# A graph network on one core: the normalization of the edge-slot rows moves from a stage of its own kind into the gather stage behind it

## The chip, the cores and the metric

The kernel runs on one core of a Trainium2 chip. The metric is the device time of one execution in microseconds. The engines of a core are TensorE (PE), VectorE (DVE), ScalarE (ACT), GpSimd (POOL) and SyncE (SP), each with its own queue in strict order; they meet at semaphores.

## The reference

Four graph layers on 100,000 nodes of 96 channels and 50,000 edges, each followed by a residual add and a layer norm. The change touches the end of the third and the start of the fourth:

```python
# end of the third layer
h = (h - mean) * rsqrt(var + BN_EPS) * bn_gamma + bn_beta      # batch norm over nodes
x = _layernorm(x + relu(h))                                     # x3, the input of the fourth layer
# fourth layer, first of two convolutions
msg = relu(x[src] + e)                                          # e: an edge's features
agg = segment_sum(msg, dst)
h = relu(relu((x + agg) @ W00 + b00) @ W01 + b01)
```

## The kernel before

Rows of nodes live in DRAM tables. Beside the table of all nodes there is a second one of "slots": one row for each sorted edge, of which the last of each destination counts. Nodes that receive nothing are done by the "base" job (dense, all nodes); nodes that receive something are done again by the "ends" job from the slots. A job (a class derived from `Rows`) walks over batches of 8 x 128 rows: 98 batches for all nodes, 49 for the slots. The tiles have DEPTH 4 slots, and a batch is loaded LEAD = 2 batches ahead through SP's queue.

A stage is a `Phase`: its own buffers and semaphores, and a barrier of all engines at its end. `slot_rows` runs one or more jobs side by side. `edge_pass` runs a gather over all edges in 56 steps of 7 x 128 edges: GpSimd issues 7 indirect loads a step (L520), VectorE adds the edge features (`join`, L538), ScalarE takes the relu (L637), VectorE adds along the destination in a chain of 8 instructions (L586), ScalarE copies the sums out of PSUM (L1831), SP stores them. Jobs can be given to an `edge_pass` too. `share` deals a job's steps evenly over the stage's steps, and every engine runs, in each step, first its part of the gather, then all shares of the first job, then those of the second, in this order.

Two kinds of job matter here:

- `NormRows` makes x3 from the mid rows: multiply by the batch norm's factor, add its shift (L1669), relu and add x (L1673), then a layer norm: row sums (L1019), centre (L1021), ScalarE's square (L1060), sum of squares (L1027), ScalarE's root (L1066), reciprocal (L1036), scale. With `by_pool=True` (the base job, tag x, names `cheb_norm_x_...`) GpSimd does the first multiply (L1651), ScalarE the last scaling (L1053), and the shift stands in PSUM. Without it (the ends job, `cheb_norm_ends_...`) VectorE does the multiply (L1667) and the scaling (L1040) too. A batch takes two steps: the even one has the adds of batch i, centre of i-1 and scale of i-2, the odd one the sum of squares of i-1.
- `GineRows` does the two matmuls of the fourth layer, half a batch (4 x 128 rows) a step: TensorE turns the rows (L1135), someone copies the turned group out of PSUM (`copy`, ScalarE L1113 if `turned_by_act`, else VectorE L1115), TensorE makes the hidden product (L1231), ScalarE its relu (L1216), TensorE the second product (L1143), VectorE takes its relu (L1194). For conv in gine1 that is 196 half batches in 199 steps, 3 or 4 of them in each step of the gather. In step q TensorE turns q+2, makes the hidden product of q+1 and the product of q:

```python
self.turn(ph, pe, q + 2)
pe.wait_ge(self.sem(ph, "copied"), h + 1)          # h = q + 1
...
eng.wait_ge(self.sem(ph, "turned"), q + 1)         # in copy, called with q + 2
```

Turned, hidden and product have two PSUM banks each.

The stages around the change are cheb_norm (12068 to 13004 us of the profile), gine1 (13004 to 13530, one edge_pass with the conv job), gine1_slots (to 14020) and gine2 (14020 to 14562, one edge_pass with a normed base job of 98 half batches).

Of the kernel before, what the change touches and what calls it, by code (L numbers as in the profile page):

```python
# [5 lines left out]
P = 128  # L6
C = 96
# [14 lines left out]
ALU = mybir.AluOpType  # L22
# [249 lines left out]
class MapScatter:  # L272
# [8 lines left out]
    def buffers(self, ph):  # L281
        self.entry = ph.sbuf("entry", [P, self.k.T, 2])
# [569 lines left out]
class Rows:  # L852
# [216 lines left out]
    def vector_setup(self, ph, dve): pass  # L1069
    def vector(self, ph, dve, q): pass  # L1070
# [552 lines left out]
class NormRows(Rows):  # L1623
# [10 lines left out]
    def buffers(self, ph):  # L1634
        self.row_buffers(ph)
        self.mid = self.tiles["mid"][:, :, :, 0:C]
        if self.by_pool:
            self.shift = ph.psum(f"{self.tag}_shift", [P, 512])[:, 0:C]

    def wide(self, n):  # L1640
        return self.k.coefficients[:, n, :].unsqueeze(1).to_broadcast([P, self.GROUP, C])
# [10 lines left out]

    def vector_setup(self, ph, dve):
        self.norm_setup(ph, dve)
        if self.by_pool:
            self.own.step(self.nc.vector.tensor_copy(self.shift, self.k.coefficients[:, 1, :]))
            self.own.wait()

    def vector(self, ph, dve, q):
        nc, i = self.nc, q // 2  # L1660
        if q % 2 == 0 and 0 <= i < self.count:
            m = i % self.DEPTH
            shift = self.shift.unsqueeze(1).to_broadcast([P, self.GROUP, C]) if self.by_pool else self.wide(1)
            mid, rows = self.mid[:, m, :, :], self.rows[:, m, :, :]
            self.landed(ph, dve, i)
            if not self.by_pool:
                nc.vector.tensor_tensor(mid, mid, self.wide(0), ALU.mult).then_inc(self.sem(ph, "scaled"), 1)  # L1667
            dve.wait_ge(self.sem(ph, "scaled"), i + 1)
            nc.vector.tensor_tensor(mid, mid, shift, ALU.add).then_inc(self.sem(ph, "moved"), 1)  # L1669
            if i >= self.DEPTH:  # L1670
                self.left(ph, dve, i - self.DEPTH)
            dve.wait_ge(self.sem(ph, "moved"), i + 1)
            nc.vector.scalar_tensor_tensor(rows, mid, 0.0, self.tiles["x"][:, m, :, 0:C], ALU.max, ALU.add)\  # L1673
              .then_inc(self.sem(ph, "filled"), 1)
        self.vector_norm(ph, dve, q)
# [8 lines left out]
def share(job, step, steps):  # L1684

    n = len(job.steps)
    return job.steps[step * n // steps:(step + 1) * n // steps]
# [87 lines left out]
def slot_rows(nc, k, name, slots, beside=()):  # L1775

    jobs = (slots,) + tuple(beside)
    with Phase(nc, name, [n for job in jobs for n in job.SEMS]) as ph:  # L1780
        for job in jobs:
            job.buffers(ph)
        block = ph.block()
        steps = len(slots.steps)

        @block.sync
        def _(sp):
            for job in jobs:
                job.sync_setup(ph, sp)
            for b in range(steps):  # L1790
                for job in jobs:
                    for q in share(job, b, steps):
                        job.sync(ph, sp, q)
            for job in jobs:
                job.sync_end(ph, sp)

        @block.gpsimd
        def _(pool):
            slots.pool_run(ph, pool)

        run_jobs(block, ph, jobs, steps)
# [686 lines left out]
def graph_layers(nc, out, x, src, dst, edge_weight, W, b, slope, w2, b2, w3, b3, w4, b4, attn_w, attn_b,  # L2488
                 fus_w, fus_b, gamma, beta, W_l0, b_l0, W_l1, b_l1, W00, b00, W01, b01, W10, b10, W11, b11):
    with ExitStack() as stack:  # L2490
        k = Resident(nc, stack, x.shape[0], src.shape[0])
# [8 lines left out]
        x2, x2_slots, conv, conv_slots = x2_all[0:NP, :], x2_all[NP:NP + EP, :], conv_all[0:NP, :], conv_all[NP:NP + EP, :]  # L2500
# [3 lines left out]
        hop_sums, mid = table("hop_sums", NP, C), table("mid", NP, WIDE)  # L2504
        x3 = table("x3", NP, C)
        x1_slots, mid_slots = (table(n, EP, WIDE) for n in ("x1_slots", "mid_slots"))
# [25 lines left out]
        with nc.Fori(0, (K_HOPS - 4) // 2):  # L2532
# [4 lines left out]
        batches, slots = NP // (P * Rows.GROUP), (0, EP // (P * Rows.GROUP))  # L2537
# [9 lines left out]
                  jobs=(GcnRows(nc, k, "base", True, high, x1, *layer, x2, turned_by_act=True),))  # L2547
# [4 lines left out]
                                              turned_by_act=True))  # L2552
# [4 lines left out]
        def propagate(name, into, table, index, jobs):  # L2557
# [9 lines left out]
        slot_rows(nc, k, "cheb_slots", ChebRows(nc, k, "ends", False, slots, sources, mid_slots, gram=(total, False), turns=2,  # L2567
                                                scatter=(by_dst, mid, k.N - 1), copies=("act", "dve", "act", "dve")))
        batch_norm(nc, k, gamma, beta)
        first, second = (W00, b00, W01, b01), (W10, b10, W11, b11)  # L2570
        x3_slots, sums1, sums2 = hop_first, hop_b, cheb_a
        slot_rows(nc, k, "cheb_norm", NormRows(nc, k, "x3", True, (0, batches), x2, mid, x3, by_pool=True),
                  (NormRows(nc, k, "ends", False, slots, x2_slots, mid_slots, x3_slots),))
        edge_pass(nc, k, "gine1", by_dst, Store(nc, k, sums1), x3, by_dst.other, added=feats,
                  jobs=(GineRows(nc, k, "conv", True, (0, batches), x3, first, conv, turned_by_act=True),))
        slot_rows(nc, k, "gine1_slots", GineRows(nc, k, "ends", False, slots, x3_slots, first, conv_slots, sums=sums1,
                                                 banks=1),
                  (GineRows(nc, k, "base", True, low, conv, second, out, skip=x3, banks=1, turned_by_act=True),))
# [1 line left out]
                  jobs=(GineRows(nc, k, "base", True, high, conv, second, out, skip=x3, turned_by_act=True),))  # L2580
# [28 lines left out]
```

## Time and profile before

| | |
|---|---|
| time, median of 3 runs | 15152.2 us (15143.7 to 15158.4) |
| the profiled execution | 15158.4 us, span 15156.7 us |
| cheb_norm | 936 us, VectorE busy 857, DMA 191 GB/s |
| gine1 | 526 us, TensorE busy 473, VectorE 283, GpSimd 381 |
| busy over the span | TensorE 30%, VectorE 58%, ScalarE 24%, GpSimd 58% |

The profile is one execution; times in its rows are us from the start of the span unless marked ns. In the windows a row is a stretch: its borders, its length, then for PE, PE's weight loads, DVE, ACT and POOL the busy us and in brackets the instructions, then the granted TensorE clock as a share of 2.4 GHz, the mean busy share of the DMA engines and GB/s. A row of lines is: line, engine, operation, out<-in, shapes, count | busy us, mean ns | idle us of the engine just before, and what ended it. A row of a timeline is: start, length, engine, line, operation, out<-in, count, and in brackets the idle time before it with what ended it.

### The profile page before, as it was taken

The page shows a single profiled execution, that of the slowest core. Times are in us where ns is not written, and L with a number is a line of the kernel's source. Part 1 is how long each engine was busy: PE and PEld are TensorE (multiplying, and loading weights), DVE is VectorE, ACT ScalarE, POOL GpSimd, SP SyncE. Part 2 cuts the span into 40 slices and gives each one's busy share as a digit, 9 for nine tenths or more (in the row PEclk, how much of TensorE's full clock was granted, in tenths as well). Part 3 has the DMA queues.
Part 4 walks back from the last instruction along what each step waited for, and adds up shares of the span by engine and source line. Part 5 has one row for each costly group of instructions (what it writes and reads, how often), then busy time and mean ns, then how long its engine had stood idle before and what let it go on. Part 6 is the DMA issues. An engine that isn't in the chain of part 4 may idle for free. (4 is left out here: it accounts for less than half of the span.)

```text
span 15156.7 us, 99573 instructions
## 1 busy us (share of the span) xinstructions
PE 4571.5 (30%) x22709; PEld 3654.3 (24%) x22709; DVE 8857.6 (58%) x14029; ACT 3678.8 (24%) x9401; POOL 8719.5 (58%) x8770
## 2 busy tenths in 40 slices
PE   0000012000000002000034444767049700589776
PEld 0000011000000002000033334545038600466544
DVE  8860445444444445322776778767444599658765
ACT  0000011000000001000632431656113233554431
POOL 0667777777777777777057510777654422540767
PEclk9955555555555555555555555778579855799555
DMA  6200234433343334211754333444234455677753
GB/s 209 108 4 1 65 102 129 118 111 110 112 118 110 111 115 132 86 54 50 247 177 141 119 106 112 135 124 137 82 104 134 135 190 193 223 251 244 222 165 109
DMA packets 953792, 1967.49 MB, mean 130 GB/s; under 512 B 322912, under 2 KB 330957, under 8 KB 949616
## 3 DMA queue, kind: packets, MB, share of 16 engines
q1 hardware_dynamic: 674928, 1585.65, 30.7%
q0 software_dynamic: 278272, 375.46, 10.5%
q8 instruction: 187, 3.06, 0.1%
q14 instruction: 405, 3.32, 0.1%
HBM read 1192.75 MB, written 783.59 MB: 130 GB/s over the span
## 5 line engine op out<-in xcount | busy, mean ns | idle before, releaser
L724 POOL DMA_INDIRECT hop_odd_raw<-hop_table,i_hop x1176 | 1112.5, 946 | 394.2 <-issue 378.5
L724 POOL DMA_INDIRECT hop_even_raw<-hop_table,i_hop x1176 | 1112.4, 946 | 387.8 <-issue 351.9
L520 POOL DMA_INDIRECT cheb_raw<-x,i_near x392 | 447.7, 1142 | 654.1 <-POOLq L89 534.9
L520 POOL DMA_INDIRECT gine_raw<-conv,i_near x392 | 396.6, 1012 | 610.5 <-POOLq L89 491.2
L1730 POOL DMA_INDIRECT own_raw<-x,i_dst x392 | 386.8, 987 | 603.0 <-POOLq L89 483.8
L981 POOL DMA_INDIRECT mid<-cheb_slots_ends_rows,dst_end x392 | 384.0, 980 | 488.2 <-DVEq L1488 371.2
L1563 PE MATMUL cheb_slots_ends_product<-folded,b_slots_ends_turned_rows 97*128 97x292 f32 (+3 forms) x3136 | 658.1, 352 | 0.0
L1563 PE MATMUL cheb_base_product<-folded,cheb_base_turned_rows 97*128 97x292 f32 x1568 | 564.4, 516 | 184.4 <-ACT cheb_base_mixed L1517 184.4
L1651 POOL TENSOR_TENSOR cheb_norm_x_mid<-cheb_norm_x_mid,coefficients 128x768 f32<-128x768 f32 x98 | 190.7, 1947 | 721.4 <-DMA cheb_norm_x_mid<-mid 721.4
L748 DVE TENSOR_TENSOR hop_odd_rows<-hop_odd_raw,hop_odd_factors 128x672 f32<-128x672 f32 x168 | 144.9, 863 | 750.5 <-DMA hop_odd_raw<-hop_table,i_hop 750.5
L748 DVE TENSOR_TENSOR hop_even_rows<-hop_even_raw,hop_even_factors 128x672 f32<-128x672 f32 x168 | 144.9, 863 | 750.0 <-DMA hop_even_raw<-hop_table,i_hop 750.0
L1563 PEld LDWEIGHTS cheb_slots_ends_product<-folded,b_slots_ends_turned_rows 96*128 96x128 f32 (+1 forms) x3136 | 544.1, 190 | 89.9
L520 POOL DMA_INDIRECT gcn_raw<-x,dst_other x392 | 382.7, 976 | 248.6 <-ACT gcn_rows L641 125.9
L520 POOL DMA_INDIRECT cheb_raw<-cheb_table,i_cheb x392 | 446.6, 1139 | 129.4 <-issue 118.9
L981 POOL DMA_INDIRECT out_dram<-gine_slots_ends_rows,dst_end x392 | 426.0, 1087 | 159.1 <-issue 104.9
L520 POOL DMA_INDIRECT gine_raw<-x,dst_other x392 | 380.8, 971 | 157.0 <-issue 118.0
L292 POOL DMA_INDIRECT x_and_map<-sort_dst_entry,src_map_end x392 | 393.7, 1004 | 128.1 <-issue 127.2
L818 PE MATMUL hop_odd_rows<-hop_odd_chain,src_carries 128*128 128x96 f32 x6 | 2.1, 450 | 1541.8 <-DVE hop_odd_chain L794 1541.8
L818 PE MATMUL hop_even_rows<-hop_even_chain,src_carries 128*128 128x96 f32 x6 | 2.1, 449 | 1535.1 <-DVE hop_even_chain L794 1535.1
L826 ACT ACTIVATE hop_odd_keeps<-src_inner 128x672 f32<-128x672 f32 x168 | 127.7, 762 | 1362.2 <-DVE hop_odd_chain L794 1314.9
L826 ACT ACTIVATE hop_even_keeps<-src_inner 128x672 f32<-128x672 f32 x168 | 127.7, 762 | 1355.6 <-DVE hop_even_chain L794 1309.1
L292 POOL DMA_INDIRECT x_and_map<-map_dst_entry,dst_map_end x392 | 381.7, 974 | 128.0 <-issue 127.2
(553 smaller groups left out, 22140.6 us busy)
## 6 DMA issues: line engine op xcount, KB each, us to landing
hop_odd_res<-hop_table SPq DMA_DIRECT2D x168, 336.0 KB
hop_table<-hop_odd_sums SPq DMA_DIRECT2D x168, 336.0 KB
hop_even_res<-hop_table SPq DMA_DIRECT2D x168, 336.0 KB
hop_table<-hop_even_sums SPq DMA_DIRECT2D x168, 336.0 KB
start_x_x<-x_and_map SPq DMA_DIRECT2D x98, 400.0 KB, 3.6
x<-start_x_rows SPq DMA_DIRECT2D x98, 400.0 KB
cheb_base_term<-x SPq DMA_DIRECT2D x98, 400.0 KB
mid<-cheb_base_rows SPq DMA_DIRECT2D x98, 400.0 KB, 4.4
```

The source lines that it names most:

```text
L292: pool.indirect_dma_start(out=self.node_map, out_offset=bass.IndirectOffsetOnAxis(ap=side.map_end[:, t:t + 1], axis=0), in_=self.entry[:, ...
L520: pool.indirect_dma_start(out=raw_rows[:, b % RAW, g, :], out_offset=None, in_=table, in_offset=bass.IndirectOffsetOnAxis(ap=index[:, t:t ...
L724: pool.indirect_dma_start(out=raw_rows[:, b % RAW, g, :], out_offset=None, in_=table, in_offset=bass.IndirectOffsetOnAxis(ap=index[:, t:t ...
L748: nc.vector.tensor_tensor(by_channel(b).rearrange("p c t -> p t c"), raw[:, b % RAW, :, :], spread(weights[:, at], C), ALU.mult).then_inc( ...
L818: nc.tensor.matmul(carried, side.carries[:, :], chain[:, (batches - 1) % LINES, :, EDGE - 1], start=True, stop=True).then_inc(s["carried"], 1)
L826: nc.scalar.activation(keeps[:, b % LINES, :, :], side.inner[:, b * EDGE:(b + 1) * EDGE].unsqueeze(1).to_broadcast([P, C, EDGE]), ACT.Copy ...
L981: pool.indirect_dma_start(out=table, out_offset=bass.IndirectOffsetOnAxis(ap=side.end[:, t:t + 1], axis=0), in_=self.wide_rows[:, m, g, :] ...
L1563: ins = nc.tensor.matmul(into[:, start - self.low:], self.turned_rows[0:rows, q % 2, j, c, :], self.k.folded[0:rows, power, start:MIX], st ...
L1651: self.nc.gpsimd.tensor_tensor(mid, mid, self.wide(0), ALU.mult).then_inc(self.sem(ph, "scaled"), 1)
L1730: pool.indirect_dma_start(out=raw[:, b % RAW, g, :], out_offset=None, in_=table, in_offset=bass.IndirectOffsetOnAxis(ap=index[:, t:t + 1], ...
```

## The change

Three things. The ends job of `NormRows` leaves cheb_norm, where it ran beside the base job, and becomes a second job of gine1's `edge_pass` (its results are read only in the stages after). The conv job of gine1 loses `turned_by_act=True`, so its 196 copies of turned groups go from ScalarE to VectorE. And the shift of the base job is no longer copied into PSUM once; L1669 reads it from the coefficients in SBUF.

```diff
-        if self.by_pool:
-            self.shift = ph.psum(f"{self.tag}_shift", [P, 512])[:, 0:C]
...
-        if self.by_pool:
-            self.own.step(self.nc.vector.tensor_copy(self.shift, self.k.coefficients[:, 1, :]))
-            self.own.wait()
...
-            shift = self.shift.unsqueeze(1).to_broadcast([P, self.GROUP, C]) if self.by_pool else self.wide(1)
...
-            nc.vector.tensor_tensor(mid, mid, shift, ALU.add).then_inc(self.sem(ph, "moved"), 1)
+            nc.vector.tensor_tensor(mid, mid, self.wide(1), ALU.add).then_inc(self.sem(ph, "moved"), 1)
...
+        slot_rows(nc, k, "cheb_norm", NormRows(nc, k, "x3", True, (0, batches), x2, mid, x3, by_pool=True))
...
-        slot_rows(nc, k, "cheb_norm", NormRows(nc, k, "x3", True, (0, batches), x2, mid, x3, by_pool=True),
-                  (NormRows(nc, k, "ends", False, slots, x2_slots, mid_slots, x3_slots),))
         edge_pass(nc, k, "gine1", by_dst, Store(nc, k, sums1), x3, by_dst.other, added=feats,
-                  jobs=(GineRows(nc, k, "conv", True, (0, batches), x3, first, conv, turned_by_act=True),))
+                  jobs=(GineRows(nc, k, "conv", True, (0, batches), x3, first, conv),
+                        NormRows(nc, k, "x3", False, slots, x2_slots, mid_slots, x3_slots)))
```

After the change the ends job's tag is x3, as the base job's.

## Rows read from the trace of the kernel before

**Rows 1.** Windows of three stages, all engines; columns as told above.

```profile
12068.00:13004.00 936.00, 0.39 (x2) 0.00 (x0) 856.93 (x986) 363.02 (x1078) 191.86 (x100) 0.50 0.55 191
13004.00:13530.00 526.00, 473.46 (x2746) 353.85 (x2746) 283.31 (x700) 320.04 (x618) 380.85 (x392) 0.90 0.78 258
...
14020.00:14562.00 542.00, 416.63 (x1374) 283.13 (x1374) 419.40 (x850) 240.48 (x520) 398.21 (x393) 0.54 0.68 214
```

**Rows 2.** Lines of GpSimd in gine1: count, busy us, mean ns, idle before.

```profile
L520 POOL DMA_INDIRECT gine_raw<-x,dst_other x391 | 379.8, 971 | 119.3 <-issue 118.0 <-ACT gine_rows L637 1.2
```

**Rows 3.** Timeline, VectorE, a base batch alone: start us, length us, idle before.

```profile
12134.25 0.95 DVE L1669 TENSOR_TENSOR cheb_norm_x_mid<-cheb_norm_x_mid,cheb_norm_x_shift 128x768 f32<-128x768 f32 x1
...
12138.03 0.20 DVE L1036 RECIPROCAL cheb_norm_x_inverse<-cheb_norm_x_root 128x8 f32<-128x8 f32 x1
...
12139.02 0.95 DVE L1027 TENSOR_REDUCE cheb_norm_x_spread<-cheb_norm_x_square 128x8 f32<-128x768 f32 x1 [0.80 <-ACT cheb_norm_x_square L1060]
12139.89 0.95 DVE L1667 TENSOR_TENSOR cheb_norm_ends_mid<-cheb_norm_ends_mid,coefficients 128x768 f32<-128x768 f32 x1
```

**Rows 4.** Timeline, GpSimd's multiply beside a base batch, then one ends batch.

```profile
12302.31 0.94 DVE L1669 TENSOR_TENSOR cheb_norm_x_mid<-cheb_norm_x_mid,cheb_norm_x_shift 128x768 f32<-128x768 f32 x1
12302.86 1.81 POOL L1651 TENSOR_TENSOR cheb_norm_x_mid<-cheb_norm_x_mid,coefficients 128x768 f32<-128x768 f32 x1 [5.30 <-DMA cheb_norm_x_mid<-mid]
12303.36 2.13 DVE L1673 SCALAR_TENSOR_TENSOR cheb_norm_x_rows<-cheb_norm_x_mid,cheb_norm_x_x 128x768 f32<-128x768 f32 x1
...
12307.37 0.91 DVE L1667 TENSOR_TENSOR cheb_norm_ends_mid<-cheb_norm_ends_mid,coefficients 128x768 f32<-128x768 f32 x1
...
12313.21 0.94 DVE L1027 TENSOR_REDUCE cheb_norm_x_spread<-cheb_norm_x_square 128x8 f32<-128x768 f32 x1
```

**Rows 5.** Lines of VectorE in cheb_norm.

```profile
L1673 DVE SCALAR_TENSOR_TENSOR cheb_norm_x_rows<-cheb_norm_x_mid,cheb_norm_x_x 128x768 f32<-128x768 f32 x98 | 133.9, 1366 | 9.9
L1021 DVE SCALAR_TENSOR_TENSOR cheb_norm_x_rows<-cheb_norm_x_total,cheb_norm_x_rows 128x768 f32<-128x768 f32 x98 | 97.1, 991 | 3.3
...
L1669 DVE TENSOR_TENSOR cheb_norm_x_mid<-cheb_norm_x_mid,cheb_norm_x_shift 128x768 f32<-128x768 f32 x98 | 92.5, 944 | 6.4 <-POOL cheb_norm_x_mid L1651 6.4
...
L1021 DVE SCALAR_TENSOR_TENSOR cheb_norm_ends_rows<-cheb_norm_ends_total,cheb_norm_ends_rows 128x768 f32<-128x768 f32 x49 | 68.3, 1395 | 1.7
L1040 DVE TENSOR_TENSOR cheb_norm_ends_rows<-cheb_norm_ends_rows,cheb_norm_ends_inverse 128x768 f32<-128x768 f32 x49 | 59.4, 1213 | 1.7
```

**Rows 6.** Lines of GpSimd in cheb_norm.

```profile
L1651 POOL TENSOR_TENSOR cheb_norm_x_mid<-cheb_norm_x_mid,coefficients 128x768 f32<-128x768 f32 x98 | 190.7, 1947 | 721.4 <-DMA cheb_norm_x_mid<-mid 721.4
```

**Rows 7.** Timeline, VectorE in gine2: join, start of the chain, what follows it.

```profile
14421.10 0.85 DVE L538 TENSOR_TENSOR gine_raw<-gine_raw,gine_feats 128x672 f32<-128x672 f32 x1
...
14422.64 0.33 DVE L586 SCALAR_TENSOR_TENSOR gine_total<-gine_bridge,dst_joins,gine_rows 128x96 f32<-128x96 f32 x1 [0.69 <-ACT gine_rows L637]
...
14425.36 0.55 DVE L1197 SCALAR_TENSOR_TENSOR gine_base_rows<-gine_base_product,gine_base_skip 128x384 f32<-128x384 f32 x1
```

**Rows 8.** Lines of VectorE in gine1: the relu out of PSUM.

```profile
L1194 DVE TENSOR_SCALAR gine_conv_rows<-gine_conv_product 128x384 f32<-128x384 f32 x196 | 106.9, 553 | 177.1 <-PE gine_conv_product L1143 170.5 <-DVE gine_conv_rows L1194 5.4 <-issue 1.0
```

**Rows 9.** Lines of VectorE in gine1_slots: the copy of a turned group.

```profile
L1115 DVE COPY e_slots_ends_turned_rows<-gine_slots_ends_turned 96x512 f32<-96x512 f32 x98 | 66.6, 679 | 7.6 <-PE gine_slots_ends_turned L1135 7.4 <-DVE gine_slots_base_rows L1197 0.2
```

**Rows 10.** Timeline, TensorE in gine1, around a pause; between these rows only more matmuls.

```profile
13213.83 1.03 PE L1143 MATMUL gine_conv_product<-gine_conv_w,gine_conv_hidden_rows 97*128 97x96 f32 x8
...
13216.00 1.03 PE L1143 MATMUL gine_conv_product<-gine_conv_w,gine_conv_hidden_rows 97*128 97x96 f32 x8
13220.43 1.09 PE L1135 MATMUL gine_conv_turned<-ident,gine_conv_x 128*96 128x128 f32 x4 [3.40 <-DMA gine_conv_x<-x]
...
13223.02 1.86 PE L1143 MATMUL gine_conv_product<-gine_conv_w,gine_conv_hidden_rows 97*128 97x96 f32 x8
...
13227.23 1.86 PE L1143 MATMUL gine_conv_product<-gine_conv_w,gine_conv_hidden_rows 97*128 97x96 f32 x8
...
13231.44 1.49 PE L1143 MATMUL gine_conv_product<-gine_conv_w,gine_conv_hidden_rows 97*128 97x96 f32 x8
```

## The prediction

> **What bounds the kernel now.** The kernel is a line of stages closed by barriers, so I read it stage by stage. The page's list of costly groups gave the names, the timeline the borders; then came the windows of the stages that the diff touches, the lines of each engine in them, and stretches of timeline where a mean does not tell who waits. All other stages keep their instructions and data, and I count their change as nothing.
>
> In cheb_norm VectorE is busy 857 of 936 us and ScalarE 363 [rows 1]: VectorE sets the end. In gine1 VectorE is busy only 283 of 526 us, and TensorE 473 at a granted clock of 0.90 [rows 1]. GpSimd there works for 380 us and pauses 118 us between gathers with no releaser, so issuing gathers takes 380 + 118 = 498 us, and ScalarE makes them wait for 1.2 us [rows 2]: the gather sets the pace, 526 / 56 = 9.4 us a step, and TensorE is just behind it. So the change takes work from a stage bound by VectorE to one in which VectorE idles 243 us. The question is whether the work fits, and what waits for whom in there.
>
> **cheb_norm after.** It keeps the 98 base batches and loses the 49 ends batches. A base batch that meets nothing takes 12139.89 - 12134.25 = 5.64 us from the first of its six VectorE instructions to the next [rows 3]. In it are 0.80 us of waiting for ScalarE's square. An ends batch that stands in between covers that wait now; with all of them gone every batch pays it, and 5.64 has it in. 98 x 5.64 = 553 us, and 20 us before the first and after the last, about 9 and 11 in the timeline of now.
>
> Then what GpSimd's multiply costs VectorE. Across 12302.86 to 12304.67 GpSimd multiplies, and the L1673 that comes in that time lasts 2.13 us, ending about 0.8 us after the multiply [rows 4]; one alone takes 0.96. L1669, which takes its shift from PSUM, ran on beside the same multiply in 0.94 us [rows 4], and its mean is 944 ns [rows 5]. So the loss now is (1366 - 957) x 98 + (991 - 958) x 98 + (1395 - 958) x 49 + (1213 - 958) x 49 = 40 + 3 + 21 + 12 = 77 us [rows 5], 0.79 us for each of the 98 multiplies [rows 6]. After the change L1669 reads its shift from SBUF, as L1673 reads its second operand, and I expect it to meet the multiply too: a multiply that arrives within L1669 has to let it end and then holds back L1673 for nearly all of its 1.81 us. Bounds: nothing, if the loads land in free stretches, and 1.81 us a batch. I take 1.1, between the measured 0.79 and that upper end and nearer to the first: 108 us. Reading SBUF instead of PSUM itself costs 13 ns, 1 us in all. cheb_norm: 20 + 553 + 108 = 681 us, from 573 to 751; with 0.79 a batch it would be 650.
>
> The Trainium skill (SBUF — State Buffer, Who interferes with whom) says that a VectorE instruction with two SBUF inputs contends with a GpSimd instruction that reads SBUF, and one with at most one such input does not. By that rule L1669 joins the contenders through this change; the trace agrees, L1673 with a mean of 1366 ns against L1669's 944 [rows 5]. If the change left L1669 out of it, 0.79 a batch would stand.
>
> **gine1 after, VectorE's work.** Per step of the 56:
> - join and chain: 4.26 us from the join to the instruction behind the chain, of which 0.69 is a wait for ScalarE's relu of the gathered rows [rows 7]. It comes where the step before ended on a variance, because ScalarE's root, sums and relu then stand in line; where it ended on a scale, it is hidden. Half of the steps: 3.57 + 0.35 = 3.92.
> - the moved batch: 12313.21 - 12307.37 = 5.84 us for seven of its eight instructions [rows 4], and 0.87 for the second reduce (12139.89 - 12139.02, [rows 3]), 6.71 us; 49 / 56 of it is 5.87.
> - conv: 199 half batches in 56 steps, 3.55 a step, each with a relu of 553 ns [rows 8] and now the copy of the turned group, 679 ns [rows 9]: 4.4 us.
> Sum 14.2 us, over the 9.4 us of the gather. VectorE becomes the bound, and even with no further wait the stage takes 56 x 14.2 + 20 = 815 us. That takes back more than the 255 us that cheb_norm gives.
>
> **gine1 after, the new wait.** The copy is what lets TensorE go on: the hidden product of half batch q+1 waits for copy q+1. ScalarE did these copies ahead of VectorE. Now they sit in VectorE's queue between join, chain and the moved batch, all conv half batches of a step in one burst. During the other 9.8 us TensorE can finish only the half batch whose copy is there, and turn one more; then it stops. So in a burst the first relu finds its product ready, but each later one waits for a full round of TensorE (turn, hidden, product), which is one behind. At the lower of the clock's two levels (1.2 GHz) a round is 13227.23 - 13223.02 = 4.21 us, at the upper (2.4 GHz) 13216.00 - 13213.83 = 2.17 us, against VectorE's own 1.23 [rows 10]. Burst of n: copy 0.68, then hidden and product without the turn (4.21 less the 0.88 from 13220.43 to the next, 3.33; 1.72 at the upper level), n - 2 more rounds, relu 0.55. For n = 3.55: 0.68 + 3.33 + 1.55 x 4.21 + 0.55 = 11.1 us at the lower level, 6.3 at the upper, 4.4 if nothing waits.
> Which level? After 3.40 us of waiting for x the clock was down, two rounds back to back passed at the lower level, and it rose in the third [rows 10]. In gine2, where TensorE's work comes in ones and twos, the mean clock is 0.54 [rows 1]. In the changed gine1 it stops every step for about 5 us, so I take the first two rounds low and a third at 2.17: n = 3 gives 0.68 + 3.33 + 4.21 + 0.55 = 8.8, n = 4 gives 10.9, at 3.55 10.0. Step: 9.8 + 10.0 = 19.8 us; stage 56 x 19.8 + 20 = 1129 us, from 922 (upper level) to 1190 (lower).
>
> The Trainium skill (TensorE: Matmul & The Clock Gate, HAM oscillation — how this bites in real kernels) describes TensorE dropping to half rate in the waits between groups, so that every group starts cold. By that rule each burst starts at the lower level, and all of it there would give 1190 us. The trace agrees on the start: 1.86 us for the product group after the pause, 1.03 before [rows 10].
>
> ScalarE loses 196 copies and gains square and root of the moved batches; it was busy 320 of 526 us and is no bound. GpSimd's queue waits more and sets nothing. SP gets 49 x 3 transfers of 384 to 400 KB in gine1 and loses them in cheb_norm: the load of an ends batch is issued two batches ahead of its use, which is over two of the long steps, and the bytes (258 GB/s in the 526 us [rows 1], 136 MB, and 49 x 1184 KB = 59 MB more) spread over twice the time.
>
> **Sum.** Profiled execution 15158.4 us (span 15156.7). 15158.4 - 936 - 526 + 681 + 1129 = 15506. The median of the runs is 6 us under the profiled one: **15500 us**, slower by 2.3%.
>
> **Rivals.**
> A, forecast: VectorE bound, each burst paced by TensorE, mostly at the lower level. Its own range is 573 + 1050 to 751 + 1190, 15310 to 15630. 77%.
> B: the same burst, but the clock stays up. For it: gine1 runs at 0.90 now. Against it: the pause in every step. 681 + 922: 15299, median 15293. It decides if TensorE's pause is too short to lower it. 14%.
> C, the other side: the product is always ready in the burst, and only VectorE's own work counts. For it: in gine2 VectorE waits little behind its chain for a product. Against it: there ScalarE makes the copies. 815 us; with cheb_norm at 681 it is +34, at 650 +3, at 573 -74: 15192 down to 15078 (median). It is faster from a port loss below 0.75 us a multiply. 8%, half of it faster, half within the bound or just above.
> D: the change does what the idle time of gine1 promises, the gather stays the bound: 681 + 526 makes 14897. It decides only if VectorE's work per step is below 9.4 us; it is 14.2. 1%.
>
> **How the numbers follow.** 0.2% (30 us) is what a measurement here tells from no change. Faster: D and half of C, 5%. Same: 4%. Slower: A, B, 91%. The 8 in 10: from 15280, which takes in B, to 15620, near the top of A.
>
> **What would show it.** The window of cheb_norm near 681 us, L1669 with a mean well above 957 ns. gine1 near 1129 us, granted clock 0.6 or so in place of 0.90; L1115 with gine_conv_turned_rows x196 at 0.68 us; L1194 idle behind TensorE's product for (10.0 - 4.4) x 56 = 310 us; TensorE's hidden waiting for VectorE's copy; GpSimd's gathers waiting for ScalarE's relu, some 600 us. Wrong if L1194 hardly waits (C), if TensorE's rounds in the burst are 2.2 us (B), or if another stage moves.

## The result: slower by 2.6%, and the trace of the kernel after

| | before | after |
|---|---|---|
| median, runs of one chip | 15147.9 us (4 runs, 15131.9 to 15158.4) | 15547.1 us (4 runs, 15538.9 to 15551.6) |
| span of the profiled execution | 15156.7 | 15560.2 |
| cheb_norm | 936 | 688 |
| gine1 | 526 | 1186 |

The ratio is 1.0264, 95% interval 1.0248 to 1.0279. The other stages kept their lengths within a few us. So the account is short: 248 us out of cheb_norm, 660 us into gine1, 412 us net. The spans of the two profiled executions differ by 403.5, the medians by 399; the profiled execution of the kernel after (15561.9 us) stands 15 us above its median.

In the kernel after, some lines have other numbers: L1649, L1661, L1663 and L1667 are before's L1651, L1667, L1669 and L1673. The stages with the same columns as [rows 1] (busy us and instructions of PE, PE's loads, DVE, ACT, POOL, then the granted clock, DMA share and GB/s):

```profile
12060.00:12748.00 688.00, 0.69 (x2) 0.19 (x1) 579.63 (x593) 309.52 (x980) 187.41 (x100) 0.50 0.51 173
12748.00:13934.00 1186.00, 737.16 (x2746) 523.59 (x2746) 735.89 (x1288) 264.03 (x520) 378.14 (x392) 0.60 0.51 164
```

In gine1 TensorE has the same 2746 records as in [rows 1], at 0.60 of its full clock in place of 0.90, and no engine is busy for even two thirds of the stage. It is a stage of waits. Read first who waits in cheb_norm, by the lines of VectorE, which answer to [rows 5]:

```profile
L1663 DVE TENSOR_TENSOR cheb_norm_x_mid<-cheb_norm_x_mid,coefficients 128x768 f32<-128x768 f32 x98 | 187.2, 1911 | 7.1 <-POOL cheb_norm_x_mid L1649 7.1
L1667 DVE SCALAR_TENSOR_TENSOR cheb_norm_x_rows<-cheb_norm_x_mid,cheb_norm_x_x 128x768 f32<-128x768 f32 x98 | 115.3, 1177 | 9.9
L1021 DVE SCALAR_TENSOR_TENSOR cheb_norm_x_rows<-cheb_norm_x_total,cheb_norm_x_rows 128x768 f32<-128x768 f32 x98 | 94.5, 964 | 3.3
L1027 DVE TENSOR_REDUCE cheb_norm_x_spread<-cheb_norm_x_square 128x8 f32<-128x768 f32 x98 | 93.4, 953 | 78.2 <-ACT cheb_norm_x_square L1060 78.2
```

The add of the shift, 944 ns from PSUM in [rows 5], now lasts 1911. Beyond the 957 ns that one takes alone, the three lines lose (1911 - 957) + (1177 - 957) + (964 - 957) = 1181 ns a batch, 116 us. The wait for the square is 78.2 / 98 = 0.80 us, as in [rows 3]. Most of the loss falls on the add of the shift itself, because of when the multiply comes: 72 of the 98 multiplies start while VectorE still sums the squares (L1027), just ahead of that add.

```profile
12307.00 1.81 POOL L1649 TENSOR_TENSOR cheb_norm_x_mid<-cheb_norm_x_mid,coefficients 128x768 f32<-128x768 f32 x1 [3.80 <-DMA cheb_norm_x_mid<-mid]
12307.65 1.97 DVE L1663 TENSOR_TENSOR cheb_norm_x_mid<-cheb_norm_x_mid,coefficients 128x768 f32<-128x768 f32 x1
```

The lines of gine1 (idle before, and what ended it, is the last part); the first answers to [rows 2], the last to [rows 8]:

```profile
L520 POOL DMA_INDIRECT gine_raw<-x,dst_other x391 | 377.1, 964 | 636.0 <-ACT gine_rows L637 525.8 <-issue 110.1
L1231 PE MATMUL gine_conv_hidden<-gine_conv_turned_rows,gine_conv_w 96*96 96x512 f32 x392 | 349.2, 990 | 437.9 <-DVE gine_conv_turned_rows L1115 437.9
...
L1115 DVE COPY gine_conv_turned_rows<-gine_conv_turned 96x512 f32<-96x512 f32 x196 | 133.6, 682 | 29.4 <-PE gine_conv_turned L1135 22.4 <-DVE gine_conv_rows L1194 7.0
...
L1194 DVE TENSOR_SCALAR gine_conv_rows<-gine_conv_product 128x384 f32<-128x384 f32 x196 | 108.5, 553 | 342.2 <-PE gine_conv_product L1143 342.2
```

VectorE and TensorE wait for each other: VectorE 342 us for products, TensorE 438 us for VectorE's copy. The gather waits behind both, for ScalarE's relu, which waits for VectorE's join. One step of the 56 shows the order. VectorE, from join to join (20.21 us, three half batches in it):

```profile
13300.35 0.84 DVE L538 TENSOR_TENSOR gine_raw<-gine_raw,gine_feats 128x672 f32<-128x672 f32 x1
...
13304.61 0.68 DVE L1115 COPY gine_conv_turned_rows<-gine_conv_turned 96x512 f32<-96x512 f32 x1
13305.20 0.54 DVE L1194 TENSOR_SCALAR gine_conv_rows<-gine_conv_product 128x384 f32<-128x384 f32 x1
13305.67 0.68 DVE L1115 COPY gine_conv_turned_rows<-gine_conv_turned 96x512 f32<-96x512 f32 x1
13309.05 0.56 DVE L1194 TENSOR_SCALAR gine_conv_rows<-gine_conv_product 128x384 f32<-128x384 f32 x1 [2.71 <-PE gine_conv_product L1143]
...
13313.34 0.56 DVE L1194 TENSOR_SCALAR gine_conv_rows<-gine_conv_product 128x384 f32<-128x384 f32 x1 [2.75 <-PE gine_conv_product L1143]
13313.81 0.95 DVE L1661 TENSOR_TENSOR gine_x_mid<-gine_x_mid,coefficients 128x768 f32<-128x768 f32 x1
...
13320.56 0.85 DVE L538 TENSOR_TENSOR gine_raw<-gine_raw,gine_feats 128x672 f32<-128x672 f32 x1
```

TensorE across the same step:

```profile
13305.34 2.02 PE L1231 MATMUL gine_conv_hidden<-gine_conv_turned_rows,gine_conv_w 96*96 96x512 f32 x2 [9.89 <-DVE gine_conv_turned_rows L1115]
13307.15 1.86 PE L1143 MATMUL gine_conv_product<-gine_conv_w,gine_conv_hidden_rows 97*128 97x96 f32 x8
...
13311.37 1.86 PE L1143 MATMUL gine_conv_product<-gine_conv_w,gine_conv_hidden_rows 97*128 97x96 f32 x8
...
13315.58 1.34 PE L1143 MATMUL gine_conv_product<-gine_conv_w,gine_conv_hidden_rows 97*128 97x96 f32 x8
```

The first relu finds its product there; the second and third wait 2.7 us each for rounds at the lower level (1.86 us a product group, as in [rows 10]). The clock rises in the group at 13315.58, which is too late: VectorE left for the moved batch at 13313.81, and TensorE will stand again.

### The profile page after: what moved, and what is told of

Its sections match the earlier page's. It is cut to its first block and busy times, and to the rows that moved or that the text cites. A ratio compares the mean times of both kernels' runs of the same rounds, so it can differ in the third digit from the quotient of the medians.

```text
span 15560.2 us, 99573 instructions
## 1 busy us (share of the span) xinstructions
PE 4824.7 (31%) x22709; PEld 3817.8 (25%) x22709; DVE 9031.6 (58%) x14224; ACT 3569.0 (23%) x9205; POOL 8697.2 (56%) x8770
## 3 DMA queue, kind: packets, MB, share of 16 engines
q0 software_dynamic: 278272, 375.46, 10.9%
## 5 line engine op out<-in xcount | busy, mean ns | idle before, releaser
L1231 PE MATMUL gine_conv_hidden<-gine_conv_turned_rows,gine_conv_w 96*96 96x512 f32 x392 | 349.2, 990 | 437.9 <-DVE gine_conv_turned_rows L1115 437.9
L1649 POOL TENSOR_TENSOR cheb_norm_x_mid<-cheb_norm_x_mid,coefficients 128x768 f32<-128x768 f32 x98 | 186.3, 1902 | 486.8 <-DMA cheb_norm_x_mid<-mid 486.8
L1936 POOL DMA_INDIRECT hop_sums<-hop_last_sums,src_end x392 | 384.0, 980 | 119.4 <-issue 119.4
```

The source lines that it names most:

```text
L1231: self.nc.tensor.matmul(self.hidden[h % self.banks][:, :, :].rearrange("c g p -> c (g p)"), self.w0[:, :], self.turned_rows[0:C, h % 2, :, ...
L1649: self.nc.gpsimd.tensor_tensor(mid, mid, self.wide(0), ALU.mult).then_inc(self.sem(ph, "scaled"), 1)
L1936: pool.indirect_dma_start(out=self.out, out_offset=bass.IndirectOffsetOnAxis(ap=ph.edge["side"].end[:, t:t + 1], axis=0), in_=ph.edge["sum ...
```

## The experiments

The kernel before was timed again beside each set of runs (15155.7, 15152.7, 15148.0 and 15147.9 us). A ratio is to the before of its own set; "after" has 15547.1 us and 1.0264. Lengths of stages are from one profiled execution each.

**1. Only the copies: before, with the copies on VectorE.**

```diff
-  jobs=(GineRows(nc, k, "conv", True, (0, batches), x3, first, conv, turned_by_act=True),))
+  jobs=(GineRows(nc, k, "conv", True, (0, batches), x3, first, conv),))
```

> The kernel before with one part of the change: in gine1 VectorE makes the 196 copies; the moved batches stay in cheb_norm, the shift in PSUM. VectorE's own work per step is 3.6 + 4.4 = 8.0 us, below the gather's 9.4. Theory of the prediction: bursts paced by TensorE, 3.6 us plus 6.3 at the upper clock, 9.9 a step, gine1 about 575 to 600 us, total +50 to +75 us (15200 to 15225); if the pauses lower the clock, 3.6 + 11.1 = 14.7 a step, 843 us, total +317 (15465). Rival (a copy that fits into VectorE's idle time costs nothing): gine1 526 us, total +0.

Measured: 15342.2 us, ratio 1.0122 (1.0107 to 1.0138). gine1 and a piece of TensorE's timeline:

```profile
13006.00:13726.00 720.00, 590.86 (x2746) 428.45 (x2746) 409.89 (x896) 213.91 (x422) 377.32 (x392) 0.76 0.61 188
```

```profile
13207.94 1.10 PE L1231 MATMUL gine_conv_hidden<-gine_conv_turned_rows,gine_conv_w 96*96 96x512 f32 x2 [2.19 <-DVE gine_conv_turned_rows L1115]
13208.88 1.03 PE L1143 MATMUL gine_conv_product<-gine_conv_w,gine_conv_hidden_rows 97*128 97x96 f32 x8
...
13217.11 1.97 PE L1231 MATMUL gine_conv_hidden<-gine_conv_turned_rows,gine_conv_w 96*96 96x512 f32 x2 [2.43 <-DVE gine_conv_turned_rows L1115]
13218.88 1.86 PE L1143 MATMUL gine_conv_product<-gine_conv_w,gine_conv_hidden_rows 97*128 97x96 f32 x8
```

The copies cost 194 us of gine1 without any moved batch. VectorE is busy 410 of 720 us, so it is not its work that counts: a copy behind the chain makes TensorE pause for over 2 us in most steps (some 40 of the 56). After one such pause the clock stayed up, after the next it was down, and its mean of 0.76 lies between; so does the time between the two values expected. The lengths of the steps go with it: those of four half batches average 11.2 us where the clock stayed up throughout (4 steps) and 15.3 where its mean was under 0.75 (14 steps).

**2. The other half: after, with the copies back on ScalarE.** The same argument, added to the kernel after.

> The changed kernel with one part undone: in gine1 ScalarE makes the 196 copies of turned groups again; the moved batches stay in gine1. Theory of the prediction (the copies in VectorE's queue stop TensorE outside the burst): VectorE waits much less for the product, its first relus at least; but ScalarE now stands behind the square and root of the moved batches and can only start a step's copies when VectorE has ended the step before, so TensorE's rounds still follow each other inside a step. Rounds at the lower clock for the most part: about 18 us a step, gine1 1028 us, total 15547 - 158 = 15390 us; with the clock up 14.2 us a step, 816 us, total 15180. Rival 1 (TensorE's rounds at the lower level bound the stage whoever copies): no change, 15547. Rival 2 (only VectorE's own instructions count, 11.75 us a step): gine1 678 us, total 15040.

Measured: 15386.9 us, ratio 1.0154 (1.0139 to 1.0170). Its gine1:

```profile
12748.00:13752.00 1004.00, 677.47 (x2746) 481.49 (x2746) 609.40 (x1092) 367.92 (x716) 382.41 (x392) 0.66 0.59 194
```

160 us come back, more than the 134 us that the copies kept VectorE busy. But with ScalarE free to copy, TensorE still waits 309 us for the copies, at 0.66 of its clock: they stand behind the moved batch's square, which waits for VectorE. So the copies are not the main cost. The moved batch is, 1004 - 526 = 478 us with the copies where they were. The two costs, 194 and 478, add up to about the 660 of both together.

**3 and 4. The shift: after with it in PSUM, before with it in SBUF.**

```diff
+            self.own.step(self.nc.vector.tensor_copy(self.shift, self.k.coefficients[:, 1, :]))
...
-            nc.vector.tensor_tensor(mid, mid, self.wide(1), ALU.add).then_inc(self.sem(ph, "moved"), 1)
+            nc.vector.tensor_tensor(mid, mid, shift, ALU.add).then_inc(self.sem(ph, "moved"), 1)
```

> The changed kernel with the shift back in PSUM, all else as changed. In the changed kernel the add of the shift lasts 1911 ns in the mean against 957 alone, the add of x 1177. Theory (it is held back by GpSimd's multiply because both its inputs are in SBUF): the add of the shift falls to 0.94 us; the multiply then falls on the add of x in part; loss per multiply from 1.18 to between 0.2 and 0.8 us, cheb_norm from 688 to 592 to 650 us, total 40 to 95 us less than the changed kernel. Rival (the loss is the multiply's own lateness or the port does not care where the shift is): within 5 us of the changed kernel.

> The kernel before with one part of the change: the shift read from SBUF. Theory (the add of the shift joins those that a multiply holds back): its mean rises from 944 ns to 1.1 to 1.5 us, partly in place of the loss that the add of x has now; cheb_norm +10 to +40 us, total +0.1 to +0.3%. Rival (place of the shift costs only 13 ns an instruction): +1 us, no difference that can be measured.

Measured: the first 15508.3 us, 39 less than after, ratio to before 1.0236 (1.0220 to 1.0251), cheb_norm 637 us in place of 688. The second 15197.3 us, ratio 1.0029 (1.0018 to 1.0041), 42 us more than before, cheb_norm 980 in place of 936. In the first the add of the shift is back at 944 ns, but the multiplies now hold back the add of x behind it, at 1617 ns in place of 1177, so only about half of the loss goes away:

```profile
L1673 DVE SCALAR_TENSOR_TENSOR cheb_norm_x_rows<-cheb_norm_x_mid,cheb_norm_x_x 128x768 f32<-128x768 f32 x98 | 158.5, 1617 | 10.3 <-DVE cheb_norm_x_mid L1669 0.5
```

VectorE in cheb_norm, before with the shift in SBUF:

```profile
L1663 DVE TENSOR_TENSOR cheb_norm_x_mid<-cheb_norm_x_mid,coefficients 128x768 f32<-128x768 f32 x98 | 145.9, 1489 | 8.4 <-POOL cheb_norm_x_mid L1649 8.4
L1667 DVE SCALAR_TENSOR_TENSOR cheb_norm_x_rows<-cheb_norm_x_mid,cheb_norm_x_x 128x768 f32<-128x768 f32 x98 | 123.7, 1262 | 9.9
...
L1040 DVE TENSOR_TENSOR cheb_norm_ends_rows<-cheb_norm_ends_rows,cheb_norm_ends_inverse 128x768 f32<-128x768 f32 x49 | 65.1, 1329 | 1.7
L1021 DVE SCALAR_TENSOR_TENSOR cheb_norm_ends_rows<-cheb_norm_ends_total,cheb_norm_ends_rows 128x768 f32<-128x768 f32 x49 | 64.8, 1323 | 1.7
```

The loss by the sum of [rows 5] is here 98 x (0.532 + 0.305 + 0.007) + 49 x (0.371 + 0.365) = 83 + 36 = 119 us against 77, and the 42 us between them are the 42 us of time. The edit moves an operand of one line from PSUM to SBUF and nothing else. The Trainium skill (SBUF — State Buffer, Who interferes with whom) has VectorE contend with GpSimd where both of its inputs are in SBUF; the trace agrees, 944 ns with the shift in PSUM beside 1489 and 1911 without.

**5. The order: after, with the shares of the two jobs dealt in turn.** The adds of a moved batch now come between conv half batches, not behind them all.

```diff
+def dealt(jobs, step, steps):
+    lists = [share(job, step, steps) for job in jobs]
+    return [(job, l[n]) for n in range(max([len(l) for l in lists] or [0])) for job, l in zip(jobs, lists) if n < len(l)]
...
-                for job in jobs:
-                    for q in share(job, b, batches):
-                        job.vector(ph, dve, q)
+                for job, q in dealt(jobs, b, batches):
+                    job.vector(ph, dve, q)
```

(the same for the other engines)

> The changed kernel, in which every engine of an edge_pass deals the shares of its jobs in turn: one conv half batch, then a moved batch's step, then the next conv half batch, in place of all conv half batches first. The same instructions. Theory (a round of TensorE that runs while VectorE works on a moved batch costs nothing, one inside a burst costs its length): about one round per step is hidden behind 5.8 us of the moved batch, the wait per step falls from 6.6 us to about 2.7, gine1 from 1186 to about 960 us (860 to 1020), total 15547 - 225 = 15320. Rival (TensorE's total work at the lower clock bounds, 4.21 us a round whatever the order): no change.

Measured: 15341.4 us, ratio 1.0125 (1.0108 to 1.0142); gine1 970 us. 206 us come back though no work is taken from any engine: VectorE works while TensorE makes the next product, and waits 170 us for it instead of 342.

```profile
12748.00:13718.00 970.00, 743.78 (x2738) 517.94 (x2738) 725.31 (x1288) 262.92 (x520) 403.32 (x382) 0.61 0.60 196
```

```profile
L1195 DVE TENSOR_SCALAR gine_conv_rows<-gine_conv_product 128x384 f32<-128x384 f32 x196 | 107.9, 550 | 170.4 <-PE gine_conv_product L1144 169.8
```

TensorE's clock is no higher (0.61 against 0.60) and its busy time no shorter (744 us against 737), so this gain is the order's and not the clock's.

**6. All three turned back but the move: dealt in turn, copies on ScalarE, shift in PSUM.**

> The interleaved kernel with ScalarE making the copies and the shift in PSUM: all three suspected costs treated, the moved batches still in gine1. Theory: ScalarE's copy of the second round now stands behind the square of the moved batch, so the rounds do not hide better than with VectorE's copies: gine1 about 930 us, cheb_norm 637, total 15147 - 1462 + 637 + 930 = 15252. If instead only VectorE's own work counts: gine1 678 us, total 15000, faster than before by 1%.

Measured: 15224.1 us, ratio 1.0048 (1.0031 to 1.0064); cheb_norm 627, gine1 895 us at a clock of 0.70.

**7. Part of the move: a quarter of the ends batches in gine1, shift and copies as before.**

```diff
+                  (NormRows(nc, k, "ends", False, (0, 37), x2_slots, mid_slots, hop_first),))
...
+                        NormRows(nc, k, "x3", False, (37, slots[1]), x2_slots, mid_slots, x3_slots)))
```

> A version meant to beat both: 37 of the 49 ends batches stay in cheb_norm, 12 run in gine1, copies on ScalarE, shift in PSUM. VectorE's work in gine1 is then about 7 us a step, under the gather's 9.4. Theory: cheb_norm about 936 - 70 = 866 us. In gine1 ScalarE stands behind a moved batch only in some steps, but each such stand may let TensorE pause and lower the clock: between 526 and 640 us, total between -70 and +45 us against before. Rival (any idle time of VectorE can be filled): gine1 526, total -70 us.

Measured: 15185.2 us, ratio 1.0022 (1.0012 to 1.0032). Twelve batches took 68 us from cheb_norm (868) and put 107 on gine1 (633), at a clock of 0.82:

```profile
12927.00:13560.00 633.00, 515.29 (x2746) 378.58 (x2746) 364.41 (x796) 330.80 (x642) 390.43 (x392) 0.82 0.73 237
```

Even few of them don't fit, though VectorE is busy for only 364 of the 633 us, 6.5 us a step. Its timeline shows what happens in the steps that they are in, ScalarE's rows first:

```profile
13220.49 0.84 ACT L1060 ACTIVATE gine_x_square<-gine_x_rows 128x768 f32<-128x768 f32 x1 [5.84 <-DVE gine_x_rows L1021]
...
13222.64 0.59 ACT L1113 ACTIVATE gine_conv_turned_rows<-gine_conv_turned 96x512 f32<-96x512 f32 x1
...
13223.28 2.02 PE L1231 MATMUL gine_conv_hidden<-gine_conv_turned_rows,gine_conv_w 96*96 96x512 f32 x2 [5.89 <-ACT gine_conv_turned_rows L1113]
```

The square stands in ScalarE's queue waiting for VectorE's centre for 5.84 us, the copy behind it is late, TensorE pauses 5.89 us, and its next matmul runs at the lower level. In the whole stage TensorE waits 88 us for copies, 26 times. That these waits, with the lowered clock behind them, are most of the 107 us is read from the trace; no run took them away from this kernel.

**8. More work for TensorE: after, with each turning done twice.** The four transposes of a half batch write the same turned group a second time.

```diff
-            for g in range(4):
+            for g in (0, 1, 2, 3) * (2 if self.tag == "conv" else 1):
```

> The changed kernel with TensorE doing the four turns of every conv half batch of gine1 twice into the same bank: 0.86 us more of TensorE per round at the lower clock, 0.43 at the upper, and nothing more for any other engine. Theory (inside a burst VectorE waits for TensorE's rounds): of the 3.55 rounds of a step 1.55 have their turn inside the wait, 1.55 x 0.86 x 56 = 75 us more at the lower level, 37 at the upper: gine1 1225 to 1260, total 15547 + 40 to 75. Rival (VectorE waits for something else, such as the latency of ScalarE's relu): within 10 us of the changed kernel.

Measured: 15527.7 us, ratio 1.0248 (1.0231 to 1.0265). The expectation missed: 784 more transposes in the rounds that VectorE waits for, and the kernel is not 40 to 75 us slower but, by the medians, 19 faster. The intervals of the two ratios overlap, so the gain itself is close to the noise; that the forecast cost is absent is not. gine1 and its line of the relu:

```profile
12748.00:13899.00 1151.00, 689.61 (x3530) 523.09 (x3530) 736.67 (x1288) 263.96 (x520) 380.48 (x392) 0.73 0.52 169
```

```profile
L1194 DVE TENSOR_SCALAR gine_conv_rows<-gine_conv_product 128x384 f32<-128x384 f32 x196 | 108.6, 554 | 260.9 <-PE gine_conv_product L1143 260.9
```

There are more records, and TensorE is busy for less time than in after (690 us against 737), with its clock at 0.73 in place of 0.60. The waits for products fell by 81 us, those of the copy for the turning rose from 22 to 69. This points to the clock as what makes the rounds long, and the next run tests it directly.

**9. The pause filled: after, with ten extra matmuls in each step where TensorE stands.**

```diff
+        for _ in range(self.fill if q == self.second and 0 <= h < n else 0):
+            self.nc.tensor.matmul(self.hidden[h % self.banks][:, :, :].rearrange("c g p -> c (g p)"), self.w0[:, :],
+                                  self.ones[:, :, :].rearrange("c g p -> c (g p)"), start=True, stop=True)
         if 0 <= h < n:
             pe.wait_ge(self.sem(ph, "copied"), h + 1)
```

`second` is the second half batch of a step. The wait for `activated`, which stood behind the one for `copied`, moves ahead of the extra matmuls.

> The kernel after, with ten extra matmuls of 96x512 on TensorE in each of the 56 steps of gine1, put where its pause is: behind the second turning of the step, ahead of the wait for VectorE's copy. They write into the hidden tile that the real matmul overwrites, so they change no result. At the upper clock one takes 0.86 us (the spacing of the rounds in the trace of turned_twice), ten 8.6 us, and the pause is 8.9 to 9.9 us. Theory that it is the clock that the pauses lower which makes the waits of VectorE long: the granted clock in gine1 goes from 0.60 to over 0.9, a round of a half batch takes 2.2 us in place of 3.2 to 4.0, VectorE's wait for the product falls from 342 us to about 190, gine1 from 1186 to 1010-1040 us, and the kernel from 15547 to about 15390 us (15350 to 15420). Rival, that the waits come from the order of the work and the latencies of the chain alone and the clock follows from them without costing anything: no gain, 15547 or more; and if the clock doesn't stay up, ten matmuls take 17 us at the lower one and stick out of the pause by 7 us a step, 56 times: up to 15940 us.

Measured: 15354.0 us, ratio 1.0138 (1.0123 to 1.0154), 193 us faster than after by 560 matmuls whose results nobody reads. gine1 ended at 13730:

```profile
12748.00:13730.00 982.00, 923.38 (x3866) 507.09 (x3866) 733.02 (x1288) 263.66 (x520) 384.06 (x392) 0.99 0.61 199
```

```profile
L1201 DVE TENSOR_SCALAR gine_conv_rows<-gine_conv_product 128x384 f32<-128x384 f32 x196 | 108.6, 554 | 152.1 <-PE gine_conv_product L1145 152.1
```

```profile
13310.01 8.75 PE L1237 MATMUL gine_conv_hidden<-gine_conv_ones,gine_conv_w 96*96 96x512 f32 x20
13319.33 1.10 PE L1243 MATMUL gine_conv_hidden<-gine_conv_turned_rows,gine_conv_w 96*96 96x512 f32 x2 [0.57 <-DVE gine_conv_turned_rows L1117]
```

The ten extra matmuls of a step are 20 records (x20). Behind them TensorE waits 0.57 us for the copy where it waited 9.89, so they fit into the pause. The clock is at 0.99, and VectorE's wait for products is 152 us in place of 342. VectorE has the same 1288 instructions as in after. So of the 660 us that gine1 gained, 1186 - 982 = 204 are the lowered clock (193 by the medians), and 982 - 526 = 456 come with VectorE's work and the order.

**10 and 11. The same in two of the faster kernels.** Three extra matmuls a step in quarter_moved, four in interleaved_scalar_psum, at the second half batch of the step.

> quarter_moved (three quarters of the ends batches in cheb_norm, the last twelve in gine1, the copies on ScalarE) with three such extra matmuls in each step of gine1. It had 15185 us, gine1 633 us at a granted clock of 0.82, and VectorE waited 193 us for products. Clock theory: the clock goes over 0.9, gine1 falls by 20 to 80 us (TensorE's room for the extra 2.6 us a step is small at 11.3 us a step), so 15100 to 15165 us, my value 15145: about even with the kernel before or faster. Rival, that gine1 is held by GpSimd's gathers (389 us busy and its issue time) or by the order of the shares: 15185 or up to 60 us more.

> interleaved_scalar_psum (the kernel after with the shares of the jobs dealt in turn, the copies on ScalarE and the shift kept in PSUM) with four such extra matmuls in each step of gine1, in the pause of 3.5 to 4.3 us that its trace shows once a step. It had 15224 us, gine1 895 us at a clock of 0.70; after each pause two rounds ran at the lower clock, at 3.6 to 3.9 us in place of 2.2. Clock theory: the clock goes over 0.85, each step is 1.5 to 3 us shorter, so 15060 to 15150 us, my value 15120, faster than the kernel before. Rival, VectorE's own busy time (608 us in gine1) and the order hold the stage: no gain, or up to 60 us of loss where the extra matmuls stick out of the pause.

Measured: 15226.5 us, ratio 1.0052 (1.0039 to 1.0066), 41 us slower than unfilled, and 15261.4 us, ratio 1.0075 (1.0062 to 1.0089), 37 slower. Both expectations missed. Windows of gine1 (PE's busy time and count, then the clock), of the first and then of the second:

```profile
12927.00:13605.00 678.00, 614.87 (x3082) 0.92 0.69 223
```

```profile
12686.00:13632.00 946.00, 775.71 (x3194) 0.82 0.63 207
```

The clock rose in both, from 0.82 and from 0.70. In the first, TensorE is busy for 615 of 678 us where it was 515 of 633, and VectorE's wait for products rose from 193 to 237 us. The likely cause is that the extra matmuls also run in the steps that had no pause; no run tests it. In the second they were in the wrong place, as its timeline shows:

```profile
13217.48 3.60 PE L1238 MATMUL gine_conv_hidden<-gine_conv_ones,gine_conv_w 96*96 96x512 f32 x8
...
13229.88 1.64 PE L1244 MATMUL gine_conv_hidden<-gine_conv_turned_rows,gine_conv_w 96*96 96x512 f32 x2 [4.47 <-issue]
```

The fill ran where VectorE waited for what came behind it, and the pause of 4.47 us came elsewhere. The next run tests this.

**12. The fill in its place.** It comes at the second half batch behind an even step of the moved norm, where the copy stands behind the square.

```diff
+                    if isinstance(job, NormRows):
+                        behind = 0 if q % 2 == 0 else behind
+                    else:
+                        behind += 1
+                        job.second = q if behind == 2 else None
```

> interleaved_filled with its four extra matmuls in another place. Its trace shows that they didn't lie in the pause: TensorE stands for 4.47 us ahead of the hidden matmul whose copy stands on ScalarE behind the square of the moved batch, and the square waits 5.80 us for VectorE's centre; the extra matmuls stood elsewhere in the step, where VectorE was waiting for the product behind them (3.57 and 3.69 us). Now they come at the second half batch behind an even step of the moved norm, ahead of that wait, 49 times; everything else as it was. Theory, place: in the pause they cost nothing (3.4 us of matmuls in 4.3 to 4.5 us) and keep the clock up, granted clock over 0.9 in gine1, VectorE's wait for products from 252 us to about 120, gine1 from 946 to 790-860 us, the kernel from 15261 to 15100-15170, my value 15135, so about the time of the kernel before. Rival, TensorE has no room for extra work in this order: gine1 stays over 895 us, as without the extra matmuls, and the kernel at 15224 us or more.

Measured: 15153.8 us (11 runs), ratio 1.0005 (0.9996 to 1.0014). It is 108 us faster than with the fill in the wrong place and 70 faster than without it. The fill ran 51 times ((3154 - 2746) / 2 = 204 extra matmuls), where the expectation says 49, and the clock reached 0.87 and not the 0.9 expected:

```profile
12686.00:13524.00 838.00, 706.21 (x3154) 0.87 0.71 234
```

So the place decides whether such a fill gains or costs time. This kernel has all 49 batches in gine1 and the time of the kernel before, no more: no version of the move that was tried beats it. Whether a longer fill would raise the clock from 0.87 to 1, and what that would be worth, was not tried.

## Why the prediction was right, and which term was mis-sized

The forecast was 15500 us with gine1 bound by VectorE and its bursts paced by TensorE (rival A); the median is 15547, 47 us above. The two stages are 64 us longer than forecast, the others 8 us shorter, and the profiled execution stands 15 us above its median where the forecast took 6. Step by step:

- **cheb_norm, 681 forecast, 688 measured.** The base batch alone held (0.80 us of wait for the square in each). The loss to GpSimd's multiply was 1.1 us a batch by choice between two bounds, and is 1.18. That closeness is in part luck, since most of the loss does not come the way the prediction tells it. It let the multiply arrive within the add of the shift and hold back the add of x for nearly 1.81 us. In the trace most multiplies arrive earlier and hold back the add of the shift itself, by 0.95 us on average (1911 ns), and the add of x by 0.22. Against the shift in PSUM this costs 51 us of cheb_norm here and 39 to 42 of time.
- **gine1, VectorE's own work, 815 forecast.** The stage without VectorE's waits for TensorE is 1186 - 342 - 22 = 822 us.
- **gine1, the burst.** This term is the one that was mis-sized: 310 us of waits forecast, 342 + 22 = 364 measured, which is nearly all of the 57 us by which the stage is longer than the 1129 forecast. A step with three half batches has its burst from 13304.61 to 13313.90, 9.3 us where 8.8 stood; one with four, in the next step of the trace, 13.1 where 10.9 stood. Over the stage 24 bursts of three average 9.2 us and 29 of four 12.4, so (9.2 - 8.8) x 24 + (12.4 - 10.9) x 29 = 53 us more, of which the bursts of four have 44. Their term is the third round, which the forecast let run at 2.17 us. In the trace the clock rises only within that round's product, as it does in the last of [rows 10] (1.49 us), so in the burst of 13.1 us the third round takes 3.89, from the relu's start at 13333.48 to the next at 13337.37. It could have been read in [rows 10]. The smaller part, in every burst, is the first hidden product with the second product behind it, forecast as 3.33 us from one start to the next; in the burst shown it is 3.7 from the start at 13305.34 to the relu at 13309.05.
- **The clock.** 0.60 forecast and 0.60 measured. The fill shows it as a cause, not a companion: with the clock at 0.99 and the same work for VectorE the stage is 982 us. That is what rival B would have been; its 922 was low by 60, since VectorE waits 152 us for products and 19 before the copies (3 of them for TensorE) even then, where (6.3 - 4.4) x 56 = 106 stood. With pauses of 6.7 to 9.9 us in most steps of after, B's condition, a pause too short to lower the clock, was far off. The Trainium skill (TensorE: Matmul & The Clock Gate, HAM oscillation — how this bites in real kernels) describes groups that start at half rate after each wait; the trace agrees, the first product group after the pause of 9.89 us takes 1.86 us.
- **The gather** waits 526 us for ScalarE's relu, where some 600 was expected. Nothing else moved.
- **Rival C** asked that the product be ready in the burst. It is so only for the first of the burst. Its 15192 us is the profiled execution's time; the median by the same sum is 15186. **Rival D** asked for less than 9.4 us of VectorE's work a step. That would not have been enough: with 12 moved batches in place of 49 VectorE is busy for 6.5 us a step, and the stage is still longer by 107 us.
- **The bounds.** The 1050 us at the lower end of A's range has no working in the prediction.

Of the 456 us that are left with the clock up, at least 733 - 526 = 207 are VectorE's own work, as it alone is busy for 733 us of the stage, and 152 + 3 = 155 are its waits for TensorE. How many of these waits another order would remove with the clock up was not tried. Dealing the shares in turn gave back 206 us at the low clock of 0.61 and the fill 193 in the old order; both shorten the same 342 us of waits, so the two gains can't be added.

## What to carry to other kernels

Idle time of an engine in one stage is no room for work from another: look at who waits in that engine's queue, and for whom the moved instructions and the waits that they bring will stand in front. VectorE idled for 243 of 526 us, and a fourth of the batches still made a loss; the trace shows a square that waited in ScalarE's queue ahead of a copy. Where TensorE's pauses recur in every step, price its rounds at the clock of the traces after such a pause, and do not let the third round be fast if the row shows it slow. Where two jobs share a queue, try dealing them in turn: here it was worth 206 us.

## What was not expected of the hardware

- More work on TensorE can shorten a stage: 560 matmuls, ten in each pause of up to 9.9 us, took 204 us from gine1. With 784 more transposes gine1 was 35 us shorter in the profiled execution, 19 us by the medians, which is close to the noise.
- In the gine1 of the kernel with only the copies on VectorE, pauses of the same length had opposite outcomes: of 22 pauses of about 2.2 us the clock stayed up behind 17, of 19 of about 2.4 us behind 11. So a pause near that length can't be priced by one row.
- Beside GpSimd's multiply a VectorE instruction with two inputs in SBUF can last twice its time on average over a whole stage (1911 ns against 957), while its neighbour with one input in PSUM has 944.
